# y's low part ahead of the slab's load on GpSimd, and the one-output product group first: a convolution attention kernel on one Trainium2 core

## The chip, the core and the metric

The kernel runs on one NeuronCore of one Trainium2 chip. The core has TensorE (PE, matrix products), VectorE (DVE), ScalarE (ACT), GpSimd (POOL) and SyncE (SP), each with a queue of its own, and 16 DMA engines that all queues share. The metric is the device time of one execution in microseconds (us), as the median of several runs.

## The reference

The input x is 2 images of 256 x 256 positions with 256 channels. The layer is an attention over 3 x 3 windows with stride 2, on the group-normalised x, added to x:

```python
x = x + _L0_conv_ref(_gn(x), attn_w, attn_b, conv_w, proj_w, proj_b)

pooled = xb.reshape(B, C, h, s, w, s).mean(axis=(3, 5))        # 2 x 2 mean
a = softmax((pooled @ attn_w.T + attn_b) * scale, axis=-1)     # 8 heads, 9 x 9 per position
cols = _unfold(v_in, k, pad, s)                                # 3 x 3 windows, stride 2
v = jnp.einsum('blpi,poi->blpo', v, Wp)                        # one 256 x 256 product per tap
o = jnp.einsum('bnlpq,bnlqd->bnlpd', a, v)                     # attention inside a window
y = _fold(o, (H, W), k, pad, s)                                # overlapping windows add up
y = y @ proj_w.T + proj_b
```

## The kernel before

Each image has 128 columns of windows, so the main work is 256 equal steps `t`, one window column each. Before them lies a pass over x for the statistics of the group norm. Each engine runs its own stream `step(t)` (written out for the first and last steps, and as loops of 60 steps in between), and the streams meet at semaphores. An engine works several steps ahead for its early stages: GpSimd in step `t` prepares the slab of column `t + 5` and x of column `t + 3` while it finishes column `t`.

Float32 precision comes from splitting each operand into a high part (rounded, by ScalarE) and a low part (the rest, by GpSimd), and adding three products. So `x_hi`/`x_lo`, `pooled_hi`/`pooled_lo` and `y_hi`/`y_lo` come in pairs.

What one step does, engine by engine:

- TensorE: `combine` (attention times v, into `psc`, L528), `project(t - 1, 1)`, the slab's transposition and the logits, then the products of v in five groups, `v_group(t + 2, 0)` to `(t + 2, 4)` (L485), with `project(t, 0)` (L538) between the third and the fourth. The groups take turns on two PSUM banks of `psv`. Group i from 2 on waits until ScalarE has taken out all of group i - 2; the table `EV` gives that count. Groups 0 and 1 hold three outputs of 256 columns together, groups 2 to 4 two outputs each.
- ScalarE: `x_hi`, its half of the copies of v to the window layout (`move_v`, DMAs issued on its queue, L251), `y_hi` (L646), the pooled slab (L637, L641), then the evacuations of the five groups (L618 for groups 0 and 1, L622 and L624 for the rest) with the softmax's exponential (L630) between.
- VectorE: y's accumulation from `psc` (`y_out`), the softmax, and `res_add` (L776), which adds the projected column to the residual tile `res`.
- SyncE: stores the probabilities (L311), issues its half of `move_v`, loads x (L304), and loads the probabilities in the layout for `combine` (14 DMAs, L324).
- GpSimd: loads the residual tile `res` (`load_res`, L414), `x_lo` (L383), `less_mean` (L378), `sum_slab` (two additions, L399 and L402), `load_slab` (L394, 512 KB of x for the next step's `sum_slab`), `y_lo` (L388), `store_res` (L432, 512 KB of the result of column `t - 1`), `bias_res` (L421).

`res` has two buffers, so `load_res(t)` waits until the store of column `t - 2`, issued one step before, has landed (`s_rs`). `load_slab` waits for the second addition of `sum_slab` before it (`s_pa`), since the slab has one buffer. `y_lo` waits for `y_hi` (`s_yh`) and for `res_add(t - 1, 1)` (`s_ra`). `project(t, 0)` on TensorE waits for `y_lo` (`s_yl`). All three of GpSimd's 512 KB transfers of a step (residual, slab, result) go through GpSimd's one DMA queue, q0 in the profile; SyncE's are on q1 and ScalarE's on q10.

Of the kernel before, what the change touches and what calls it, by code (L numbers as in the profile page):

```python
# [23 lines left out]
KP = Q * (GT + 1)  # L24
YR = NG * GR
BANKS = ((0, 3), (3, 6), (6, 8), (8, 10))
EV = (2, 3, 5, 7, 9)
VD = 16 * NG
AD = 16 * (GT + 1)
SM = 6  # L30
# [23 lines left out]
def lin(t, k, m=0):  # L54

    return k * t + m if isinstance(t, int) else (BODY * k) * t.i + (k * t.c + m)
# [7 lines left out]
def ring(t, n):  # L64
    return (t if isinstance(t, int) else t.c) % n


def image(t):
    return (t if isinstance(t, int) else t.c) // J


def present(t):
    return (not isinstance(t, int)) or 0 <= t < NT
# [27 lines left out]
def build(nc, x, conv_wt, attn_wt, attn_b, proj_wt, proj_b, avg_m, ident_m, out):  # L101
    with ExitStack() as ctx:
# [121 lines left out]
        def wait(eng, s, v):  # L224
            if isinstance(v, int) and v <= 0:
                return
            eng.wait_ge(s, v)  # L227
# [15 lines left out]
        def move_v(eng, t, first, last):  # L243
            k, r = ring(t, 2), ring(t, 3)

            wait(eng, s_vev, lin(t, EV[-1], EV[-1]))
            for g in range(first, last):
# [5 lines left out]
        def y_columns(t):  # L253

            k = ring(t, 2)
            return y3[:, :, 0:2 + k:1 + k, 1:1 + 2 * P]
# [98 lines left out]
        def _(pool):  # L355
# [30 lines left out]
            def y_lo(t):  # L386
                wait(pool, s_yh, lin(t, 1, 1))
                nc.gpsimd.tensor_tensor(yl[:], y_columns(t), yh[:].bitcast(F32), ALU.subtract).then_inc(s_yl, 1)  # L388

            def load_slab(t):  # L390
                b = image(t)
                wait(pool, s_pa, lin(t, 2))
                src = x[b].rearrange("(i e) w c -> i e (w c)", e=2)[:, :, bass.ds(lin(t, 2 * C, -2 * C * J * b), 2 * C)]
                pool.dma_start(slab[:], src).then_inc(s_sl, 16)  # L394
# [39 lines left out]
            def step(t):  # L434
                if present(t):
                    load_res(t)
                if present(t + 3):
                    x_lo(t + 3)
                if present(t + 4):
                    less_mean(t + 4)  # L440
                if present(t + 5):
                    sum_slab(t + 5)
                if present(t + 6):
                    load_slab(t + 6)
                if present(t + -1):
                    wait(pool, s_ra, lin(t, 2))
                if present(t):
                    y_lo(t)
                if present(t + -1):
                    store_res(t + -1)  # L450
                if present(t):
                    bias_res(t)
# [16 lines left out]
        def _(pe):  # L469
# [7 lines left out]
            def product(t, bank, at, row, ki, n):  # L477

                k = ring(t, 2)
                first = (ODD - 1, 0, ODD)[ki]  # L480
                kj = slice(0, 2) if n == 2 else slice(2, 3)
                terms = [(x_part, w_part, a) for a in range(2)
                         for x_part, w_part in ((xl, wvh), (xh, wvl), (xh, wvh))]
                for m, (x_part, w_part, a) in enumerate(terms):
                    last = nc.tensor.matmul(psv[:, bank, at * C:(at + n) * C],  # L485
                                            x_part[:, k, 2 * a + row, first:first + P],
                                            w_part[:, a, ki, kj].rearrange("p j c -> p (j c)"),
                                            start=(m == 0), stop=(m == len(terms) - 1))
                return last

            def v_group(t, i):
                bank = (ring(t, 2) + i) % 2
                if i == 0:
                    wait(pe, s_lo, lin(t, 1, 1))
                wait(pe, s_vev, lin(t, 9, EV[i - 2]) if i >= 2 else lin(t, 9, EV[3 + i] - 9))
                if i == 0:
                    product(t, bank, 0, 0, 0, 1)
                    last = product(t, bank, 1, 0, 1, 1)
                elif i == 1:
                    last = product(t, bank, 0, 0, 2, 1)  # L500
                else:
                    last = product(t, bank, 0, 1, i - 2, 2)
                last.then_inc(s_vmm, 1)
# [83 lines left out]
            for h in range(2):  # L587
                last = column_products(0, h, h)
            last.then_inc(s_pj, 1)

        @block.scalar
        def _(act):
            act.wait_ge(s_w2, 16)
            nc.scalar.activation(wvh[:], wvt, ACT.Copy).then_inc(s_wh, 1)
            act.wait_ge(s_w4, 16)
            nc.scalar.activation(wph[:], wpt, ACT.Copy).then_inc(s_wph, 1)
            act.wait_ge(s_w3, 16)
            nc.scalar.activation(wah[:], wat, ACT.Copy).then_inc(s_wah, 1)
            for b in range(B):
                act.wait_ge(s_st, STAT_STEPS * b + 6)  # L600
                nc.scalar.activation(gstd, gstd, ACT.Sqrt).then_inc(s_sta, 1)

            def x_hi(t):
                k = ring(t, 2)
                wait(act, s_xm, lin(t, 1, 1))
                wait(act, s_vmm, lin(t, 5, -5))
                nc.scalar.activation(halves(xh, k), by_parity(k), ACT.Copy).then_inc(s_xh, 1)  # L607

            def v_out(t, i):
                k, bank = ring(t, 3), (ring(t, 2) + i) % 2  # L610
                b = image(t)
                wait(act, s_vmm, lin(t, 5, i + 1))
                if i == 2:
                    wait(act, s_vg[ring(t, 2)], pairs(t, VD))
                if i < 2:
                    for n in range(2 - i):
                        ki = 2 * i + n
                        nc.scalar.activation(vtok[:, k, 3 * ki + 1], psv[:, bank, n * C:(n + 1) * C], ACT.Copy,  # L618
                                             scale=vscale[:, b, ki:ki + 1]).then_inc(s_vev, 1)
                else:  # L620
                    ki = i - 2
                    nc.scalar.activation(vtok[:, k, 3 * ki + 2], psv[:, bank, 0:C], ACT.Copy,  # L622
                                         scale=vscale[:, b, ki:ki + 1]).then_inc(s_vev, 1)
                    nc.scalar.activation(vtok[:, (k + 1) % 3, 3 * ki], psv[:, bank, C:2 * C], ACT.Copy,  # L624
                                         scale=vzero[:] if is_last(t) else vscale[:, b, ki:ki + 1]).then_inc(s_vev, 1)

            def exp(t):
                k = ring(t, 2)
                wait(act, s_sm, lin(t, SM, 3))
                nc.scalar.activation(tl[:], tl[:], ACT.Exp, scale=SCALE).then_inc(s_exp, 1)  # L630

            def pool_out(t):
                b = image(t)
                wait(act, s_um, lin(t, 1, 1))
                wait(act, s_l, lin(t, 1))
                for a in range(2):
                    last = nc.scalar.activation(psx[:, a * P:(a + 1) * P], psx[:, a * P:(a + 1) * P], ACT.Identity,  # L637
                                                scale=pscale[:, b, a:a + 1], bias=pbias[:, b, a:a + 1])
                last.then_inc(s_pu, 1)
                wait(act, s_pu, lin(t, 1, 1))  # L640
                nc.scalar.activation(ph[:], psx[:, 0:2 * P].rearrange("p (a i) -> p a i", a=2), ACT.Copy).then_inc(s_ph, 1)  # L641

            def y_hi(t):
                wait(act, s_pj, lin(t, 2))
                wait(act, s_ye, lin(t, 4, 4))
                nc.scalar.activation(yh[:], y_columns(t), ACT.Copy).then_inc(s_yh, 1)  # L646

            act.wait_ge(s_ps, 3)
            act.wait_ge(s_zero, ZEROED)

            def step(t):
                here, ahead = present(t), present(t + 2)
                if present(t + 3):
                    x_hi(t + 3)
                if present(t + 1):
                    move_v(act, t + 1, NG // 2, NG)
                if here:
                    y_hi(t)
                if present(t + 4):
                    pool_out(t + 4)  # L660
                if ahead:
                    v_out(t + 2, 0)
                    v_out(t + 2, 1)
                if present(t + 3):
                    exp(t + 3)
                if ahead:
                    v_out(t + 2, 2)
                    v_out(t + 2, 3)
                    v_out(t + 2, 4)

            run(act, step)
            act.wait_ge(s_pj, 2 * NT)
            nc.scalar.activation(yh[:, :, 1], y3[:, :, 1, 1:1 + 2 * P], ACT.Copy).then_inc(s_yh, 1)
# [151 lines left out]
```

## Time and profile before

| | us |
|---|---|
| median of 3 runs | 4922.3 |
| lowest and highest run | 4918.07 and 4926.19 |
| profiled execution, its time | 4911.98 |
| its span, first to last instruction | 4910.4 |

| engine | busy us | share of the span |
|---|---|---|
| PE (matmul) | 4148.9 | 84% |
| POOL | 3408.3 | 69% |
| DVE | 2996.4 | 61% |
| ACT | 1951.9 | 40% |

The DMA engines move 240 GB/s over the span: q1 (SyncE) takes 41.2% of their time, q0 (GpSimd) 24.1%, q10 (ScalarE) 13.8%.

The profile has one execution. A busy share is the share of the span in which the engine ran an instruction. TensorE's matmuls overlap, so its share says how closely they follow each other and not how near it is to its peak. A wait is put down to the event that released it. The chain that ended last follows, from the last instruction back, what released each one, and so names what sets the time.

### The profile page before, as it was taken

Reading aid. Unit: us, or ns where it says so; the run is one execution under the profiler, and the core shown is the slowest. Engines: PE = TensorE matmul, PEld = TensorE weight load, DVE = VectorE, ACT = ScalarE, POOL = GpSimd, SP = SyncE. Lnnn points to the kernel's source line nnn. Section 1 sums busy time; section 2 is a strip of 40 time slices with the busy share of each in tenths; the row PEclk is TensorE's granted clock in tenths of the full one; section 3 lists DMA queues with packets and bytes.
Section 4 is the critical chain, followed back from the end, with each engine's and each line's share of the span. In section 5 each row is a group of like instructions: output and inputs, shape, how many; then the busy total and the mean of one; then the engine's idle time right before and its main releaser. Section 6 shows DMA issues by size and latency. Waiting matters only on the chain.

```text
span 4910.4 us, 154696 instructions
## 1 busy us (share of the span) xinstructions
PE 4148.9 (84%) x59924; PEld 3627.1 (74%) x59924; DVE 2996.4 (61%) x5456; ACT 1951.9 (40%) x3849; POOL 3408.3 (69%) x2322
## 2 busy tenths in 40 slices
PE   0002999999999999999999999999999999999998
PEld 0002888888887888888888888788888888888887
DVE  8997555555555655555555556555655555656554
ACT  0001444444444444444444444444444444444443
POOL 0002777777777777777777777777777777777775
PEclk9999999999999999999999999999999999999999
DMA  9784888887787888888888888888887788888885
GB/s 373 312 366 163 232 233 237 238 236 232 233 233 231 235 234 232 241 231 236 237 236 240 233 240 237 231 232 233 240 240 232 237 237 239 235 233 241 234 236 171
DMA packets 1000864, 1180.74 MB, mean 240 GB/s; under 512 B 416580, under 2 KB 863944, under 8 KB 995784
## 3 DMA queue, kind: packets, MB, share of 16 engines
q1 hardware_dynamic: 715400, 607.59, 41.2%
q0 software_dynamic: 110656, 402.70, 24.1%
q10 hardware_dynamic: 174080, 160.50, 13.8%
q8 instruction: 487, 7.98, 0.7%
q14 instruction: 241, 1.97, 0.1%
HBM read 627.02 MB, written 220.18 MB: 173 GB/s over the span
## 4 chain that ended last, share of the span: by engine, by line
POOL 41%; DMA 31%; issue 18%; DVE 4%; PE 3%; POOLq 1%; ACTq 1%; ACT 1%; DVEq 0%; SPq 0%
DMA out_y<-res 27%; POOL yl L388 11%; POOL xraw L378 10%; POOL xl L383 7%; POOL slab L399 6%; DMA agvg<-in_x 4%; POOL sums L402 4%; POOL res L414 2%; PE psv L485 1%; DVE slab L683 1%; DVE res L683 1%; ACTq L251 1%; PE psp L538 1%; POOLq L227 1%; POOL slab L394 1%
## 5 line engine op out<-in xcount | busy, mean ns | idle before, releaser
L485 PE MATMUL psv<-wvh,xl 128*128 128x256 f32 (+1 forms) x3072 | 1071.9, 349 | 130.3 <-ACT vtok L618 130.3
L528 PE MATMUL psc<-agvg 126*32 126x78 f32 x40960 | 1108.4, 252 | 29.4 <-issue 6.9
L528 PEld LDWEIGHTS psc<-agvg 126*32 126x32 f32 x40960 | 986.9, 112 | 182.7 <-issue 100.3
L485 PE MATMUL psv<-wvl,xh 128*128 128x256 f32 (+1 forms) x3072 | 1043.0, 340 | 0.0
L485 PE MATMUL psv<-wvh,xh 128*128 128x256 f32 (+1 forms) x3072 | 1040.0, 339 | 0.0
L646 ACT ACTIVATE yh<-y 128x1024 fp32r<-128x1024 f32 x256 | 273.1, 1067 | 1427.1 <-issue 1198.3
L767 DVE TENSOR_TENSOR y<-psc,y 128x156 f32<-128x156 f32 x1016 | 298.6, 294 | 797.3 <-PE psc L528 786.9
L485 PEld LDWEIGHTS psv<-wvh,xl 128*128 128x128 f32 x3072 | 580.5, 189 | 231.1 <-ACT vtok L618 182.8
L538 PE MATMUL psp<-wph,yl 128*128 128x256 f32 x2052 | 628.6, 306 | 142.2 <-POOL yl L388 136.2
L622 ACT ACTIVATE vtok<-psv,vscale 128x256 f32<-128x256 f32 x768 | 364.4, 474 | 912.9 <-PE psv L485 906.8
L414 POOL DMA_DIRECT2D res<-in_x x254 | 183.6, 723 | 750.4 <-DMA out_y<-res 720.2
L383 POOL TENSOR_TENSOR xl<-xraw,xh 128x1024 fp32r<-128x1024 f32 x256 | 624.3, 2439 | 82.4 <-ACT xh L607 77.9
L776 DVE TENSOR_TENSOR res<-psp,res 128x512 f32<-128x512 f32 (+1 forms) x512 | 353.6, 691 | 507.4 <-PE psp L538 265.9
L388 POOL TENSOR_TENSOR yl<-y,yh 128x1024 fp32r<-128x1024 f32 x256 | 612.0, 2391 | 35.0 <-ACT yh L646 29.7
L485 PEld LDWEIGHTS psv<-wvh,xh 128*128 128x128 f32 x3072 | 580.0, 189 | 73.2
L421 POOL TENSOR_TENSOR res<-res,pb 128x1024 f32<-128x1024 f32 (+1 forms) x256 | 616.1, 2407 | 5.5
L485 PEld LDWEIGHTS psv<-wvl,xh 128*128 128x128 f32 x3072 | 580.6, 189 | 45.5
L538 PEld LDWEIGHTS psp<-wph,yl 128*128 128x128 f32 x2052 | 385.9, 188 | 288.5 <-POOL yl L388 224.2
L538 PE MATMUL psp<-wph,yh 128*128 128x256 f32 x2052 | 575.0, 280 | 0.0
L538 PE MATMUL psp<-wpl,yh 128*128 128x256 f32 x2052 | 574.6, 280 | 0.0
L394 POOL DMA_DIRECT2D slab<-in_x x256 | 185.2, 723 | 553.9 <-DVE vtok L708 384.6
L378 POOL TENSOR_TENSOR xraw<-xraw,gmean 128x1024 f32<-128x1024 f32 x256 | 507.4, 1982 | 0.0
(81 smaller groups left out, 7143.9 us busy)
## 6 DMA issues: line engine op xcount, KB each, us to landing
agvg<-in_x SPq DMA_DIRECT2D x32, 4096.0 KB, 12.1
slab<-in_x POOLq DMA_DIRECT2D x256, 512.0 KB, 6.1
xraw<-in_x SPq DMA_DIRECT2D x512, 256.0 KB, 4.4
res<-in_x POOLq DMA_DIRECT2D x254, 512.0 KB
out_y<-res POOLq DMA_DIRECT2D x254, 512.0 KB, 5.4
agvg<-vtok ACTq DMA_DIRECT2D x1024, 126.0 KB
agvg<-vtok SPq DMA_DIRECT2D x1024, 126.0 KB
scr_probs<-tl SPq DMA_DIRECT2D x256, 324.0 KB
```

Source lines behind the costliest of these rows:

```text
L378: nc.gpsimd.tensor_tensor(cols, cols, mean, ALU.subtract).then_inc(s_xm, 1)
L383: nc.gpsimd.tensor_tensor(halves(xl, k), by_parity(k), halves(xh, k).bitcast(F32), ALU.subtract).then_inc(s_lo, 1)
L388: nc.gpsimd.tensor_tensor(yl[:], y_columns(t), yh[:].bitcast(F32), ALU.subtract).then_inc(s_yl, 1)
L399: nc.gpsimd.tensor_tensor(slab[:, 0], slab[:, 0], slab[:, 1], ALU.add).then_inc(s_pa, 1)
L414: pool.dma_start(res[:, k], columns(x, t)).then_inc(s_rl[k], 16)
L421: nc.gpsimd.tensor_tensor(tile, tile, pb[:].unsqueeze(1).unsqueeze(1).broadcast_to([P, 2, n, C]), ALU.add).then_inc(s_rb, 1)
L485: last = nc.tensor.matmul(psv[:, bank, at * C:(at + n) * C], x_part[:, k, 2 * a + row, first:first + P], w_part[:, a, ki, kj].rearrange("p ...
L528: last = nc.tensor.matmul(psc[part, s % 2, n // 4, 3 * GR * (g - g0):3 * GR * (g - g0 + 1)], vg[0:KP, k, g, n * HD:(n + 1) * HD], probs[:, n],
L538: last = nc.tensor.matmul(psp[:, into], y_part[:, a, 1 - n, h * P:(h + 1) * P], w_part[:, a], start=(m == 0), stop=(m == len(terms) - 1))
L622: nc.scalar.activation(vtok[:, k, 3 * ki + 2], psv[:, bank, 0:C], ACT.Copy, scale=vscale[:, b, ki:ki + 1]).then_inc(s_vev, 1)
L767: nc.vector.tensor_tensor(y3[:, :, 1 + k, rows], y[:, :, 0], y3[:, :, 1 + k, rows], ALU.add)
L776: nc.vector.tensor_tensor(tile, psp[:, 2 - n:], tile, ALU.add).then_inc(s_ra, 1)
```

## The change

Two edits.

On GpSimd, `y_lo(t)` and the wait for `res_add(t - 1, 1)` that belongs to it stand ahead of `load_slab(t + 6)`. The slab's load is now issued between `y_lo` and `store_res`.

On TensorE, the first group of v (i = 0) holds one output (tap row 2) and the second (i = 1) two (tap rows 0 and 1), where it was two and one. `EV[0]` becomes 1, so group 2 waits for one evacuation. ScalarE takes out one output after group 0 and two after group 1; where these evacuations stand among its other instructions stays.

```diff
-EV = (2, 3, 5, 7, 9)
+EV = (1, 3, 5, 7, 9)
...
                 if present(t + 5):
                     sum_slab(t + 5)
-                if present(t + 6):
-                    load_slab(t + 6)
                 if present(t + -1):
                     wait(pool, s_ra, lin(t, 2))
                 if present(t):
                     y_lo(t)
+                if present(t + 6):
+                    load_slab(t + 6)
                 if present(t + -1):
                     store_res(t + -1)
...
                 if i == 0:
+                    last = product(t, bank, 0, 0, 2, 1)
+                elif i == 1:
                     product(t, bank, 0, 0, 0, 1)
                     last = product(t, bank, 1, 0, 1, 1)
-                elif i == 1:
-                    last = product(t, bank, 0, 0, 2, 1)
...
                 if i < 2:
-                    for n in range(2 - i):
-                        ki = 2 * i + n
+                    for n in range(1 + i):
+                        ki = 2 - 2 * i + n
```

GpSimd's queue in one step of the written-out part, from the slab's second addition to the next step's residual load, before (ISA and REGISTER_ALU are the sequencer's address work; a wait stands at the row that holds it):

```order
L402 TENSOR_TENSOR sums<-slab 128x256 [waits s_slab_summed]
L227 REGISTER_ALU
L394 ISA [waits s_slab_summed]
L394 DMA slab<-in_x 128x2x512
L227 REGISTER_ALU
L388 TENSOR_TENSOR yl<-y,yh 128x1024 [waits s_y_hi,s_res_added]
L432 DMA out_y<-res 128x2x512
L421 TENSOR_TENSOR res<-res,pb 128x1024 [waits s_res_loaded1]
L414 ISA [waits s_res_stored0]
L414 DMA res<-in_x 128x2x512
```

The same place after the change:

```order
L402 TENSOR_TENSOR sums<-slab 128x256 [waits s_slab_summed]
L227 REGISTER_ALU
L388 TENSOR_TENSOR yl<-y,yh 128x1024 [waits s_y_hi,s_res_added]
L227 REGISTER_ALU
L394 ISA [waits s_slab_summed]
L394 DMA slab<-in_x 128x2x512
L432 DMA out_y<-res 128x2x512
L421 TENSOR_TENSOR res<-res,pb 128x1024 [waits s_res_loaded1]
L414 ISA [waits s_res_stored0]
L414 DMA res<-in_x 128x2x512
```

Two DMAs on the one queue, the slab's load and the result's store, now follow each other with nothing between; before, `y_lo` stood between them.

ScalarE's queue around the evacuations of the first two groups, before:

```order
L641 ACTIVATE ph<-psx 128x256 [waits s_pooled_evacuated]
L227 REGISTER_ALU
L618 ACTIVATE vtok<-psv,vscale 128x256 [waits s_v_products]
L618 ACTIVATE vtok<-psv,vscale 128x256
L227 REGISTER_ALU
L618 ACTIVATE vtok<-psv,vscale 128x256 [waits s_v_products]
L227 REGISTER_ALU
L630 ACTIVATE tl<-tl 128x648 [waits s_softmax_steps]
```

And after the change:

```order
L641 ACTIVATE ph<-psx 128x256 [waits s_pooled_evacuated]
L227 REGISTER_ALU
L618 ACTIVATE vtok<-psv,vscale 128x256 [waits s_v_products]
L227 REGISTER_ALU
L618 ACTIVATE vtok<-psv,vscale 128x256 [waits s_v_products]
L618 ACTIVATE vtok<-psv,vscale 128x256
L227 REGISTER_ALU
L630 ACTIVATE tl<-tl 128x648 [waits s_softmax_steps]
```

One evacuation instead of two stands behind the first wait for products, and two behind the second. The orders of VectorE and SyncE are the same in both kernels.

## Rows read from the trace of the kernel before

**Rows 1.** The page: the chain that ended last, by engine and by line.
```profile
POOL 41%; DMA 31%; issue 18%; DVE 4%; PE 3%; POOLq 1%; ACTq 1%; ACT 1%; DVEq 0%; SPq 0%
DMA out_y<-res 27%; POOL yl L388 11%; POOL xraw L378 10%; POOL xl L383 7%; POOL slab L399 6%; DMA agvg<-in_x 4%; POOL sums L402 4%; POOL res L414 2%; PE psv L485 1%; DVE slab L683 1%; DVE res L683 1%; ACTq L251 1%; PE psp L538 1%; POOLq L227 1%; POOL slab L394 1%
```

**Rows 2.** Waits, 560 to 4790 us: who waited for whom, total us, times, longest.
```profile
POOL res L414 <- DMA out_y<-res: 702.5, 237, 5.0
...
PE psp L538 <- POOL yl L388: 126.9, 193, 3.1
...
PE psv L485 <- ACT vtok L618: 121.4, 245, 2.2
...
POOL xl L383 <- ACT xh L607: 46.5, 82, 4.1
POOL slab L394 <- ACT yh L646: 40.3, 62, 0.9
```

**Rows 3.** Timeline of POOL, one step: start us, duration us, instruction, [idle before].
```profile
3008.45 0.72 POOL L414 DMA_DIRECT2D res<-in_x  x1 [2.60 <-DMA out_y<-res]
3009.36 2.42 POOL L383 TENSOR_TENSOR xl<-xraw,xh 128x1024 fp32r<-128x1024 f32 x1 [0.19 <-ACT xh L607]
...
3015.05 0.74 POOL L402 TENSOR_TENSOR sums<-slab 128x256 f32<-128x256 f32 x1
3016.44 0.72 POOL L394 DMA_DIRECT2D slab<-in_x  x1 [0.65 <-POOL sums L402]
3017.18 2.41 POOL L388 TENSOR_TENSOR yl<-y,yh 128x1024 fp32r<-128x1024 f32 x1
3019.50 0.74 POOL L432 DMA_DIRECT2D out_y<-res  x1
...
3025.59 0.72 POOL L414 DMA_DIRECT2D res<-in_x  x1 [2.92 <-DMA out_y<-res]
```

**Rows 4.** DMA issues of that step, 3008 to 3025 us: x count, KB, us to landing.
```profile
slab<-in_x POOLq DMA_DIRECT2D x1, 512.0 KB, 6.2
out_y<-res POOLq DMA_DIRECT2D x1, 512.0 KB, 5.4
```

**Rows 5.** The same of a slow step, 4738 to 4755 us.
```profile
slab<-in_x POOLq DMA_DIRECT2D x1, 512.0 KB, 7.2
out_y<-res POOLq DMA_DIRECT2D x1, 512.0 KB, 6.6
```

**Rows 6.** The same of a quick step, 4772 to 4788 us.
```profile
slab<-in_x POOLq DMA_DIRECT2D x1, 512.0 KB, 5.1
out_y<-res POOLq DMA_DIRECT2D x1, 512.0 KB, 4.8
```

**Rows 7.** Landings of L394 and then L432 in the steady part, 560 to 4790 us.
```profile
DMA to landing us min/median/max: 4.6/6.1/8.1
...
DMA to landing us min/median/max: 3.8/5.4/7.5
```

**Rows 8.** L394's landings at 420 to 470 us (no store), L432's at 4810 to 4890 us (no slab).
```profile
DMA to landing us min/median/max: 4.0/4.1/4.9
...
DMA to landing us min/median/max: 3.2/3.4/5.1
```

**Rows 9.** Timeline of PE, then ACT, in the step of rows 3.
```profile
3017.66 0.50 PE L485 MATMUL psv<-wvh,xl 128*128 128x512 f32 x1 [0.22 <-ACT vtok L618]
...
3019.64 0.39 PE L538 MATMUL psp<-wph,yl 128*128 128x256 f32 x1 [0.32 <-POOL yl L388]
...
3016.77 1.20 ACT L618 ACTIVATE vtok<-psv,vscale 128x256 f32<-128x256 f32 x3
3018.63 0.75 ACT L630 ACTIVATE tl<-tl 128x648 f32<-128x648 f32 x1 [0.66 <-DVE tl L744]
```

**Rows 10.** Timeline of SP in the same step: when q1's transfers are issued.
```profile
3015.16 1.51 SPq L304 DMA_DIRECT2D xraw<-in_x  x2
3016.78 5.95 SPq L324 DMA_DIRECT2D agvg<-scr_probs  x14
```

## Prediction, written before the changed kernel ran

> **What bounds the kernel now.** I read first the chain that ended last [rows 1]: GpSimd's instructions hold 41% of it and the landing of the result's store, `out_y<-res`, 27%; TensorE, busy for 84% of the span, holds 3%. So I looked next at GpSimd's waits [rows 2]: 237 times its residual load (L414) stands for a store to land, 702.5 us in all, or 2.96 us a time. The timeline of one step [rows 3] shows this as a ring that closes on itself: the residual load starts at 3008.45, GpSimd works down to the issue of the store at 3019.50 (11.05 us), the store takes 5.4 us to land [rows 4], and 0.65 us later the next residual load starts, at 3025.59. Together 17.1 us, which is the step: 245 steps in the 4230 us of rows 2 are 17.27 each. Nothing of TensorE lies on the ring. The reader should see that **the ring is made of GpSimd's issue order and of one DMA's landing**, and that a change pays only if it shortens one of the two.
>
> TensorE runs close behind. It waits for `y_lo` for 126.9 us and for ScalarE's evacuation of v for 121.4 us [rows 2], 0.52 and 0.50 us a step. Without these its own work would fit a step of 17.27 - 1.02 = 16.25 us. That is the floor under everything below, 245 x 1.02 = 250 us less than now.
>
> **The change, part by part.**
>
> *Product groups.* The same 18 products run, and three evacuations. Before, group 2 stands 0.22 us for ScalarE [rows 9], because the first group's two evacuations, in the block of three at 3016.77, come late. With one output first, that single evacuation, a third of the block's 1.20 us, ends near 3017.2, and the bank is free when the second group's products end at 3017.44 (3017.66 less the wait of 0.22); the 0.50 us a step go. The two evacuations after the second group end two thirds of 1.20 us behind that, near 3018.3, later than the block's present end of 3017.97, but the exponential behind them starts at 3018.63 because VectorE is what it waits for. So they cost nothing; without that cover it would be 0.3 us for the softmax. The gain on TensorE costs or gives nothing in time either: the cover is GpSimd's ring, and TensorE only waits longer for `y_lo`. Were the ring not there, this part alone would give 245 x 0.50 = 122 us.
>
> *`y_lo` ahead of the slab's load.* Three terms on the ring, by the step of rows 3.
>
> First, issue. The slab's load starts 0.65 us after the additions end at 3015.79, since its address work waits for them on the sequencer. From there to the store's issue at 3019.50 are 3.71 us. After the change `y_lo` (2.41 us) starts at once, the address work runs beneath it, then comes the slab's load, 0.74 us to the next start, then the store: 3.15 us. **-0.56 us.** The store's own address work lies beneath the slab's load. `y_lo` needs `y_hi` earlier; TensorE, which sets when `y_hi` comes, is released 1.4 us earlier by `y_lo` (its end moves from 3019.59 to 3018.20), so I cost this at nothing (a rival below prices it).
>
> Second, `x_lo`'s wait for ScalarE's `x_hi`: 46.5 us over 245 steps [rows 2], 0.19 in the step shown. ScalarE follows TensorE's last group, which moves 1.4 us ahead with `y_lo`. **-0.19 us**, and zero at worst.
>
> Third, the landing of the store. The load and the store are 512 KB each and go through one queue, q0. Before, the store is issued 3.06 us behind the load, after it 0.74 us. Compare three steps [rows 4, 5, 6]: the load lands in 6.2, 7.2 and 5.1 us and the store in 5.4, 6.6 and 4.8. With 3.06 us between the issues the store lands 2.3, 2.5 and 2.8 us behind the load, and by the medians of the steady part [rows 7] 3.06 + 5.4 - 6.1 = 2.4. The store's landing goes along with the load's over a spread of 2 us, and with no load ahead of it the median is 3.4 [rows 8]. I read this as a store that already stands partly behind the load, so that bringing it closer brings its data no closer. No row shows two such transfers 0.74 us apart, so bounds: from above, the load still takes 6.1 and the store lands 2.4 behind it, 6.1 + 2.4 - 0.74 = 7.76 us after its issue, +2.36; from below, the longest landing without a load ahead, 5.1 [rows 8], -0.3. I take the load at 5.1, as in the quick step [rows 6], because the hardware queues' traffic is tied to TensorE's and ScalarE's progress and moves ahead by 1.4 us while the load moves back by 1.8 (from 3016.44 to 3018.20): the loads of x that SyncE issues at 3015.16 [rows 10] will be through by then, though its 14 loads of probabilities will not. So 5.1 + 2.4 - 0.74 = 6.76 us, **+1.36 us.**
>
> What the row shows is a distance of 2.3 to 2.8 us between the two landings. [...]
>
> *Sum.* -0.56 - 0.19 + 1.36 = +0.61 us a step, x 245 = +149 us. The last six steps have no slab's load and do not change; the few written-out steps in the middle have a smaller address gap, which is worth under 5 us. The profiled execution took 4911.98 us, 10.3 (0.2%) under the median of 4922.3; I add to the median: **5071 us**, 3.0% slower. If the -0.19 fails, 5118.
>
> **The rivals.**
>
> *The queue is clear by then, and the kernel gets faster.* The ring breaks even at a landing of 5.4 + 0.75 = 6.15 us. If the load, with its neighbours gone, lands as at the start of the loop, 4.1 us [rows 8], the store lands 4.1 + 2.4 - 0.74 = 5.76 after its issue, the sum is -0.39 us and the time 4827 us. At the lower bound the ring would fall by 1.05 us, beneath TensorE's 16.25, and the time would stop near 4672. For it: a store with nothing ahead lands in 3.4 us, so much of its 5.4 is the neighbours'. Against: in the steady part no load landed under 4.6 [rows 7], and those at 4.1 had almost no traffic beside them.
>
> The Trainium skill's DMA: Bandwidth & Descriptors, Anatomy of one DMA, gives a DMA as a fixed 2.0 us, mostly completion, plus its bytes at 436 GB/s; 512 KB are 3.2 us by it, and the 3.2 to 3.4 us of the lone stores [rows 8] agree. By that rule an estimate for the second of two is 1.2 us behind the first, which with the load at 5.1 gives a landing of 5.56 and some 4777 us; the 2.3 to 2.8 us of rows 4 to 6 are against it.
>
> *Fully behind, with nothing relieved.* The load stays at 6.1 us: +2.36 - 0.75 = +1.61 us, 5317 us. For it: the probability loads (SyncE's queue, 3016.78 to 3022.73 [rows 10]) now meet both transfers. Against: a longer step spreads the same bytes over more time.
>
> *`y_lo` stands for `y_hi`, and holds the load and the store behind it.* In 62 steps `y_hi` is named as what ended the gap after the additions [rows 2], 40.3 us in all. If each costs its 0.65 us, 5111 us. Against: TensorE comes earlier.
>
> *It cancels.* The three terms are of like size and the ring is left where it was, 4922 us.
>
> **How the numbers follow.** Forecast (a landing of 6.2 to 7.3 us; its own range 4950 to 5190): 0.54. Clear queue: 0.22. Fully behind: 0.14. `y_hi` stall: 0.05. Cancelled: 0.05. The likeliest time is 5071. The range of 4830 to 5220 leaves out half of the clear queue and most of what lies fully behind, 2 in 10. A change of 0.2% is about the least that a measurement of this kernel can tell from none. Faster 0.22, same 0.05, slower 0.73.
>
> **What would show it.** Right: `y_lo` starts where the additions end, with no gap of 0.65 us left ahead of the slab's load; load and store 0.74 us apart; the store's landing at a median near 6.8 us and the load's near 5.1; the residual load's wait at 2.96 + 1.36 = 4.3 us a step, some 1060 us; TensorE's wait for the evacuation of v gone, and its wait for `y_lo` grown to 17.88 - 16.25 = 1.6 us, some 400 us; `x_lo`'s wait gone. Wrong: a median landing of the store under 6.15 us, with the kernel faster; or the residual load no longer waiting for the store, with TensorE on the chain.

## The result, and the profile after

The changed kernel takes 4863.24 us (median of 4 runs, 4855.22 to 4870.91), the kernel before 4921.66 us beside it: a ratio of 0.9891, with a 95% interval of 0.9872 to 0.9909. It is 58 us faster, where 149 us slower was forecast. The profiled execution took 4870.91 us, 41 us under the profiled one of before; the medians are further apart because that one lay under the median of before and this one over the median of after.

The waits of the changed kernel, 560 to 4740 us (who waited for whom: total us, times, longest):

```profile
POOL res L414 <- DMA out_y<-res: 803.3, 221, 5.5
...
PE psp L538 <- POOL yl L388: 164.7, 155, 4.1
...
PE psv L485 <- ACT vtok L618: 49.0, 92, 1.2
...
POOL yl L388 <- ACT yh L646: 10.1, 12, 6.7
POOL xl L383 <- ACT xh L607: 8.3, 10, 1.8
```

Against [rows 2], the residual load waits longer for the store, 3.63 us a time instead of 2.96; `x_lo`'s wait is nearly gone (46.5 to 8.3 us), and TensorE's wait for the evacuation of v fell from 121.4 to 49.0 us and became a longer wait for `y_lo`, 164.7 us instead of 126.9. `y_lo` itself hardly waits for `y_hi`, 10.1 us in all.

One step of GpSimd in the changed kernel, as a timeline, chosen because its length (17.02 us) and its load's landing (5.1 us) are near the steady part's:

```profile
3376.07 0.72 POOL L414 DMA_DIRECT2D res<-in_x  x1 [3.76 <-DMA out_y<-res]
3376.82 2.45 POOL L383 TENSOR_TENSOR xl<-xraw,xh 128x1024 fp32r<-128x1024 f32 x1
...
3382.53 0.74 POOL L402 TENSOR_TENSOR sums<-slab 128x256 f32<-128x256 f32 x1
3383.23 2.39 POOL L388 TENSOR_TENSOR yl<-y,yh 128x1024 fp32r<-128x1024 f32 x1
3385.55 0.72 POOL L394 DMA_DIRECT2D slab<-in_x  x1
3386.27 0.73 POOL L432 DMA_DIRECT2D out_y<-res  x1
...
3393.09 0.72 POOL L414 DMA_DIRECT2D res<-in_x  x1 [3.67 <-DMA out_y<-res]
```

Against [rows 3]: the gap of 0.65 us ahead of the slab's load is gone, and from the end of the additions (3383.27) to the store's issue are 3.00 us instead of 3.71. The load and the store are 0.72 us apart. The store's landing stands in the chain of this step:

```profile
3386.27 6.19 DMA out_y<-res
```

It was 5.4 us [rows 4]. For the steady part the store's landing follows from the idle time of the residual load (times | busy, mean ns | idle before):

```profile
L414 POOL DMA_DIRECT2D res<-in_x x243 | 175.8, 723 | 899.0 <-DMA out_y<-res 803.3 <-issue 95.8
```

The same group in the kernel before, 560 to 4790 us:

```profile
L414 POOL DMA_DIRECT2D res<-in_x x244 | 176.3, 723 | 732.7 <-DMA out_y<-res 702.5 <-issue 30.2
```

That is 3.70 us a step against 3.00. The store's issue and `bias_res` ahead of it take 3.15 us, and 0.65 us of address work follow the landing [rows 3], so the store lands 3.15 + 3.70 - 0.65 = 6.2 us after its issue, where the same working gives 5.5 for the kernel before. These are means. The pieces of the chain that name the store agree: 200 of them between 560 and 4760 us have a mean of 6.2 and a median of 6.1 us, against 5.5 and 5.4 before. The slab's load lands sooner than before, at a median of 5.0 us against 6.1 [rows 7]:

```profile
DMA to landing us min/median/max: 4.5/5.0/6.6
```

So the store now lands 6.2 + 0.72 - 5.0 = 1.9 us behind the load; in the step shown it is 1.8. The chain that ended last still runs through GpSimd and the store:

```profile
POOL 34%; DMA 30%; issue 22%; PE 5%; DVE 4%; ACTq 3%; ACT 2%; POOLq 1%; DVEq 0%; SPq 0%
```

### The profile page after: what moved, and what is told of

Same layout as the page of the kernel before. It is cut to its first block, busy times and chain, and to the rows that moved or that the text cites. A ratio compares the mean times of both kernels' runs of the same rounds, so it can differ in the third digit from the quotient of the medians.

```text
span 4869.4 us, 154696 instructions
## 1 busy us (share of the span) xinstructions
PE 4129.6 (85%) x59924; PEld 3639.3 (75%) x59924; DVE 2998.5 (62%) x5456; ACT 1947.5 (40%) x3849; POOL 3399.2 (70%) x2322
## 4 chain that ended last, share of the span: by engine, by line
POOL 34%; DMA 30%; issue 22%; PE 5%; DVE 4%; ACTq 3%; ACT 2%; POOLq 1%; DVEq 0%; SPq 0%
DMA out_y<-res 26%; POOL xl L383 11%; POOL xraw L378 9%; POOL slab L399 6%; DMA agvg<-in_x 4%; ACTq L251 3%; POOL slab L394 3%; PE psv L485 3%; POOL yl L388 2%; PE psp L538 1%; DVE slab L683 1%; DVE res L683 1%; POOL res L421 1%; POOL res L414 1%; POOL sums L402 1%
## 5 line engine op out<-in xcount | busy, mean ns | idle before, releaser
L528 PE MATMUL psc<-agvg 126*32 126x78 f32 x40960 | 1113.1, 252 | 41.8 <-issue 14.8
L394 POOL DMA_DIRECT2D slab<-in_x x256 | 185.5, 725 | 387.1 <-DVE vtok L708 385.6
```

Source lines behind the costliest of these rows:

```text
L528: last = nc.tensor.matmul(psc[part, s % 2, n // 4, 3 * GR * (g - g0):3 * GR * (g - g0 + 1)], vg[0:KP, k, g, n * HD:(n + 1) * HD], probs[:, n],
```

## The experiments

**Each edit alone.** The first takes the groups of the changed kernel with GpSimd's order of before, the second the reverse.

```diff
 e1_groups_only (from the changed kernel)
+                if present(t + 6):
+                    load_slab(t + 6)
                 if present(t + -1):
                     wait(pool, s_ra, lin(t, 2))
                 if present(t):
                     y_lo(t)
-                if present(t + 6):
-                    load_slab(t + 6)
```

> Only the group order on TensorE is changed; GpSimd's order is that of before. Ring theory (GpSimd's issue order plus the store's landing set the step): the wait of TensorE for the evacuation of v (121 us in the steady part) nearly goes and turns into a longer wait for y_lo; the store's landing stays at a median of 5.4 us; at most x_lo's wait (46 us) is won, so 4880 to 4922 us. TensorE theory (the gain of the change came from the groups): 4863 us or less, and the residual load's wait for the store falls.

> Only y_lo is moved ahead of the slab's load; the groups are those of before. Ring theory: the whole gain is here, 4850 to 4880 us, the store issued 0.73 us behind the slab's load and landing about 6.2 us after its issue. TensorE theory: no gain, 4915 us or more.

The groups alone: 4914.87 us, a ratio of 0.9998 (0.9983 to 1.0012). `y_lo` alone: 4863.93 us, 0.9901 (0.9875 to 0.9927). The whole gain is `y_lo`'s. TensorE's waits with the groups alone, 560 to 4790 us, then the store's landing there:

```profile
PE psp L538 <- POOL yl L388: 226.3, 236, 3.7
PE psv L485 <- ACT vtok L618: 34.4, 75, 1.6
...
DMA to landing us min/median/max: 3.4/5.4/7.5
```

TensorE won 87 us at the evacuations and lost 99 us at `y_lo` [rows 2]; the store lands as before. One wait has turned into another.

**The slab's load behind the store.** If the ring is the bound and the load ahead of the store on their queue makes the landing long, the load belongs behind the store.

```diff
 e3_slab_behind_store (from the changed kernel)
-                if present(t + 6):
-                    load_slab(t + 6)
                 if present(t + -1):
                     store_res(t + -1)
+                if present(t + 6):
+                    load_slab(t + 6)
```

> The slab's load is issued behind the result's store (y_lo, store, load). Ring theory: with nothing ahead of it on its queue the store lands 3.4 to 4.7 us after its issue, the ring shrinks to some 9.6 + 4.2 + 0.6 = 14.4 us, under TensorE's own 16.25, and the time falls to 4670 to 4740 us with TensorE on the chain. Saturation theory (the DMA engines' total load sets the landing, whatever stands ahead in the queue): the landing stays over 5.4 us and the time within 1% of 4863 us.

4582.87 us, 0.9324 (0.9301 to 0.9346), below the 4670 to 4740 expected. The store's issue, the load's and the next residual load in one step, then the store's landings and the group of `x_lo` (560 to 4500 us), then the chain that ended last:

```profile
3014.57 0.73 POOL L432 DMA_DIRECT2D out_y<-res  x1
3015.29 0.72 POOL L394 DMA_DIRECT2D slab<-in_x  x1
...
3019.07 0.72 POOL L414 DMA_DIRECT2D res<-in_x  x1 [0.63 <-DMA out_y<-res]
```

```profile
DMA to landing us min/median/max: 3.4/4.1/5.9
```

```profile
L383 POOL TENSOR_TENSOR xl<-xraw,xh 128x1024 fp32r<-128x1024 f32 x247 | 599.8, 2428 | 395.5 <-ACT xh L607 395.4
```

```profile
PE 82%; DVE 7%; DMA 4%; issue 4%; ACTq 1%; ACT 1%; POOL 0%; DVEq 0%; SPq 0%; POOLq 0%
```

The same bytes move in each step, and the store lands in 4.1 us instead of 6.2. The ring has left the chain, and TensorE holds 82% of it; 247 steps of `x_lo` in 3940 us are 15.95 us each. The rival of a landing set by the DMA engines' total load falls.

The same order with the groups of before:

> The slab's load behind the store, as in the run before it, but with the groups of before (two outputs first). With GpSimd's ring no longer setting the step, TensorE does, and the wait for the evacuation of v (0.50 us a step in the kernel before) is on the chain: ring theory 4583 + 245 x 0.50 = 4705 us, within 40 us. If the groups don't matter in any order of GpSimd's queue: 4583 us.

4697.58 us, 0.9556 (0.9539 to 0.9572), 115 us over the run with the new groups; the forecast was 122. TensorE's wait is back on the path (chain, where ScalarE's share rises from 1% to 4%, then waits from 560 to 4500 us):

```profile
PE 79%; DVE 6%; issue 6%; DMA 4%; ACT 4%; ACTq 0%; DVEq 0%; POOL 0%; SPq 0%; POOLq 0%
```

```profile
PE psv L485 <- ACT vtok L618: 53.2, 241, 0.8
```

So the group edit is worth 115 us once the ring no longer covers it, and nothing before that. The size fits better than its parts: this wait is 0.22 us a step here and not the 0.50 of [rows 2], where 115 us are 0.47. The weight loads ahead of these matmuls (the profile's PEld rows) wait 102.5 us for the same evacuations, 0.43 us a step.

The load one place further back, behind `bias_res`:

> The slab's load one place further back, behind bias_res. The store's landing is as with the load behind the store (4.1 us), and TensorE is the bound, so 4583 us within 0.3%; if the load now lands too late for the next step's first addition, GpSimd waits for it and the time rises.

4642.67 us, 0.9430 (0.9403 to 0.9458), 60 us over the load right behind the store. The expectation of 0.3% missed. The store lands at 4.1 us again (560 to 4400 us):

```profile
DMA to landing us min/median/max: 3.2/4.1/6.1
```

TensorE is still the chain's main part (78%), and no wait of GpSimd for the slab shows. From 560 to 4400 us `y_lo` waits 55.1 us for `y_hi` instead of 21.1, and TensorE's matmuls wait 78 us in all instead of 39. What makes them wait, and so what costs the 60 us, was not settled.

**Distance between load and store.**

```diff
 e8_bias_between (from the changed kernel)
                 if present(t + 6):
                     load_slab(t + 6)
+                if present(t):
+                    bias_res(t)
                 if present(t + -1):
                     store_res(t + -1)
-                if present(t):
-                    bias_res(t)
```

> bias_res is put between the slab's load and the store, so the store is issued about 3.1 us behind the load, as in the kernel before, but y_lo stays ahead of both. Theory that the store lands a fixed stretch behind the load: load landing 5.1, store about 1.8 behind it, so 3.8 to 4.1 us after its own issue, and 4840 to 4900 us. Neighbour theory (the other queues set the store's landing, 5.4 us after its issue as before): the ring grows by about 1.5 us a step, 5200 us or more.

5038.23 us, 1.0251 (1.0229 to 1.0273): between the two times expected, so neither theory holds. The residual load's idle time and the slab load's landings, 560 to 4700 us:

```profile
L414 POOL DMA_DIRECT2D res<-in_x x232 | 167.6, 723 | 1025.9 <-DMA out_y<-res 980.5 <-issue 45.4
```

```profile
DMA to landing us min/median/max: 4.1/4.6/6.9
```

The residual load now follows the store at once, so the landing is 0.73 + 1025.9 / 232 - 0.65 = 4.5 us. With the load landing at 4.6 and the issues 3.1 us apart, the store is 3.0 us behind the load: at the same distance as in the kernel before it was 2.4. The stretch is not fixed. The time follows from the ring: `bias_res`, 2.4 us, now lies on it ahead of the store, and the landing gives back 6.2 - 4.5 = 1.7 us, so 0.7 us a step stay; the run takes 175 us more than the changed kernel.

**The load's data taken away.** From the second load on, 32 of the 512 KB are moved.

```diff
 e5_after_small_load, e6_before_small_load
-                src = x[b].rearrange(...)[:, :, bass.ds(lin(t, 2 * C, -2 * C * J * b), 2 * C)]
-                pool.dma_start(slab[:], src).then_inc(s_sl, 16)
+                n = 2 * C if isinstance(t, int) and t == 0 else C // 8
+                src = x[b].rearrange(...)[:, :, bass.ds(lin(t, 2 * C, -2 * C * J * b), n)]
+                pool.dma_start(slab[:, :, 0:n], src).then_inc(s_sl, 16)
```

> The changed kernel with the slab's load cut to a sixteenth (32 of 512 KB, from the second load on; the pooled means, and so the attention, are left wrong). Issue and semaphores stay, 0.73 us between load and store. Queue theory (the load's data ahead on the queue made the store's landing 6.1 us): the landing falls to 3.4 to 4.4 us and the time to TensorE's floor, 4570 to 4680 us. Neighbour theory (SyncE's and ScalarE's transfers made it): it stays over 5 us.

> The kernel before with the slab's load cut to a sixteenth in the same way, 3.1 us ahead of the store. Queue theory of the prediction (the store at 5.4 us already stands behind the load's data): the landing falls to 3.4 to 4.2 us, the ring to 15.5 us, and the time to TensorE's floor near 4670 us. Neighbour theory (load and store were late together because the same other transfers held both): the landing stays at 4.9 us or more and the time over 4780 us.

The changed kernel with the small load: 4559.25 us in one run, just under the 4570 expected. The kernel before with it: 4825.8 us in one run. The store's landings (its line is L433 here), 560 to 4500 us, first with `y_lo` ahead, then in the order of before:

```profile
DMA to landing us min/median/max: 3.3/3.8/6.3
```

```profile
DMA to landing us min/median/max: 3.2/3.4/5.8
```

In the order of before the load's data made 5.4 - 3.4 = 2.0 us of the landing; in the changed order it makes 6.2 - 3.8 = 2.4 us (2.3 by the median of 6.1). The neighbour theory, which had the landing stay at 4.9 or more, falls. But the second time is far from the 4670 us expected. GpSimd's step in it, TensorE's first matmul behind `y_lo`, and ScalarE's last evacuations and `x_hi` (L608 here):

```profile
3002.61 0.72 POOL L415 DMA_DIRECT2D res<-in_x  x1 [0.85 <-DMA out_y<-res]
3005.23 2.44 POOL L383 TENSOR_TENSOR xl<-xraw,xh 128x1024 fp32r<-128x1024 f32 x1 [1.90 <-ACT xh L608]
...
3013.06 2.39 POOL L388 TENSOR_TENSOR yl<-y,yh 128x1024 fp32r<-128x1024 f32 x1
...
3022.04 2.42 POOL L383 TENSOR_TENSOR xl<-xraw,xh 128x1024 fp32r<-128x1024 f32 x1 [1.95 <-ACT xh L608]
...
3015.51 0.38 PE L539 MATMUL psp<-wph,yl 128*128 128x256 f32 x1 [0.36 <-POOL yl L388]
...
3020.06 0.47 ACT L623 ACTIVATE vtok<-psv,vscale 128x256 f32<-128x256 f32 x1 [0.55 <-PE psv L486]
...
3020.78 1.17 ACT L608 ACTIVATE xh<-xraw 128x1024 fp32r<-128x1024 f32 x1
```

With the store out of the way, GpSimd waits 1.9 us for `x_hi`, and this closes another ring: `x_lo` starts at 3005.23, `y_lo` ends 10.2 us later at 3015.45, TensorE's `project` (3015.51), last groups and their evacuations follow, `x_hi` ends 6.5 us later at 3021.95, and the next `x_lo` starts at 3022.04. That is 16.8 us a step, only half a microsecond under the ring of the store. The page's chain for this run does not follow this ring (ACT 1%, PE 3%): it has the gap ahead of `x_lo` under issue, 31% in all. So the ring is read from the timeline, and the run with the new groups beside it tests it:

> The kernel before with the slab's load cut to a sixteenth (pooled means left wrong) and the new groups; y_lo stays behind the load. Second-ring theory (y_lo's end, TensorE's project and last two groups, their evacuations, x_hi, x_lo and GpSimd's work down to y_lo make 10.2 + 6.5 + 0.1 = 16.8 us, and the first three groups are not in it): the time stays at 4826 us within 25, the wait for the evacuation of v turns into a longer one for y_lo. TensorE-floor theory: 115 us less, 4710 us.

4812.16 us, 0.9798 (0.9769 to 0.9827), 14 us under the single run without them, not 115. TensorE's waits, 560 to 4700 us, with the groups of before and then with the new ones:

```profile
PE psp L539 <- POOL yl L388: 81.0, 202, 1.8
PE psv L486 <- ACT vtok L619: 56.7, 245, 0.8
```

```profile
PE psp L539 <- POOL yl L388: 185.6, 227, 2.3
...
PE psv L486 <- ACT vtok L619: 2.5, 7, 0.7
```

Again one wait turns into the other, and the ring through `x_hi` keeps its length: `x_lo` waits for `x_hi` 423.2 us in 239 waits with the groups of before and 438.6 in 243 with the new ones. The changed kernel with the small load differs from this run by `y_lo`'s place alone and takes 4559 us in its one run: with the store's ring out of the way, moving `y_lo` is worth 253 us, as it shortens this second ring.

Last, the small load with `bias_res` between:

> bias_res between load and store, with the load cut to a sixteenth (pooled means left wrong); with the full load the store landed 4.65 us after its issue there. If the load's data held it even 3.1 us ahead: 3.4 to 3.6 us now. If SyncE's store of the probabilities and its loads held it: 4.3 us or more still.

4865.88 us in one run; the residual load's idle time, 560 to 4700 us:

```profile
L415 POOL DMA_DIRECT2D res<-in_x x241 | 174.1, 722 | 905.6 <-DMA out_y<-res 856.7 <-issue 48.9
```

The landing is 0.73 + 905.6 / 241 - 0.65 = 3.8 us, between the two expected bands and nearer the first. With the full load it was 4.5 by the same working, not the 4.65 of the expectation. So the load's data costs the store 0.7 us here, where in the kernel before it cost 2.0, with the same 3.1 us between the issues. One thing that differs is SyncE: in the steps read, its loads of x are issued 3.6 us or more ahead of the slab's load, against 1.3 in the kernel before [rows 3 and 10].

## Why the prediction was wrong, point by point

**The bound was right.** GpSimd's ring with the store's landing sets the step; taking it away put TensorE on the chain and won 333 us.

**The groups: right in time, not in the wait.** No time while the ring covers them (0.9998), and 115 us where 122 were forecast once it doesn't. But the wait for the evacuation of v was to be gone, and 49.0 us of it stay. That 115 came so close to 122 has some luck in it, since the matmuls' wait without the cover is 0.22 us a step and not the 0.50 that the 122 came from.

**Issue: right in kind, somewhat small.** -0.56 forecast, 3.71 to 3.00 us measured, -0.71.

**`x_lo`'s wait: right.** -0.19 forecast, -0.16 measured (46.5 us over 245 steps to 8.3 over 244).

**The landing: the step that failed.** The prediction took the load at 5.1 us, and it is 5.0. It then added 2.4 us from the load's landing to the store's, as a stretch that the store keeps at any distance ("bringing it closer brings its data no closer"), and got 6.76 us, +1.36. The stretch measured 1.9 with the issues 0.72 us apart, and the landing 6.2, +0.70 against the 5.5 that the same working gives for the kernel before. Of the 0.66 us that the term was too large, 0.5 are the stretch; the load's landing and the base (the median of 5.4 for a mean of 5.5) are some 0.1 each.

The load's data does hold the store, by 2.0 us before and 2.4 after, as far as one run of each small load shows. But a distance between landings is not the price of a queue. Without the load's data the store of before would land 3.06 + 3.4 - 6.1 = 0.4 us behind the load's landing; the changed one 0.72 + 3.8 - 5.0 = -0.5, so ahead of it; and with `bias_res` between 3.1 + 3.8 - 4.6 = 2.3 behind. These parts come from the distance of the issues, and the first went when the two were brought together. The runs do not show what makes the load's data itself cost 2.0, 2.4 or 0.7 us; that the other queues' transfers do is a guess that was not tested. That load and store were late in the same steps [rows 4 to 6] does not say how much of it was a queue and how much a common cause.

[Rows 8] were read wrongly too. The stores at 3.4 us were not alone on the DMA engines: from 4810 to 4890 us q1 took 27.8% of their time and q10 14.8%. What these stores lacked is the load ahead of them on their own queue, so "much of its 5.4 is the neighbours'" is not what the rows show. The small load in the order of before says the same: the store lands in 3.4 us with q1 at 39.0% and q10 at 14.8% (560 to 4500 us), much as with the full load (38.1% and 15.3%). Nor had the loads at 4.1 us "almost no traffic beside them": q1 took 26.5% from 420 to 470 us.

With the measured terms the sum closes: -0.71 - 0.16 + 0.70 = -0.17 us a step, times 245 = -42 us, and the two spans differ by 41. The break-even was +0.75, so 0.66 us in one term turned the sign. The rival of the clear queue had the side right, though not its reason: the load landed at 5.0 us and not at 4.1, and the store came closer behind it.

The Trainium skill, DMA: Bandwidth & Descriptors, Anatomy of one DMA, puts the fixed part of a DMA at 2.0 us and the rest at 436 GB/s; an estimate by these figures has the second of two 1.2 us behind the first. The 1.8 to 1.9 us measured lie above that and below my 2.4, with SyncE's transfers on the same engines (q1 took 38.4% of their time from 3385.3 to 3393 us of the changed kernel). The Trainium skill, DMA: Bandwidth & Descriptors, Queues, rings and completion order, has each DMA engine consume descriptors in ring order, though a later one may finish its write before an earlier one. The store that lands 2 us sooner with the load behind it agrees with the order.

**The floor was wrong twice.** I put TensorE's own step at 16.25 us under everything. With the load behind the store a step takes 15.95 us, so taking the two waits of matmul rows off the step understated what TensorE could give back. The weight loads' rows have 214.2 and 171.6 us for the same two waits in the kernel before (560 to 4790 us), 1.57 us a step, which would put the floor at 15.7; the measured step lies between the two. And between this floor and the store's ring lay the second ring through `x_hi`, 16.8 us, which I had not seen because in the kernel before it shows as a mere 0.19 us of `x_lo`'s wait. Moving `y_lo` takes 1.4 us out of it; with `y_lo` left behind the load it would have stopped any gain at half a microsecond a step.

**The rival of `y_hi`: did not happen.** 10.1 us in all.

## What to carry to other kernels

Where a ring closes through one DMA's landing, try issuing that DMA ahead of the other transfers of its queue: here the same load in three places gave 4922, 4863 and 4583 us. Then try each place behind it, since one place further back gave 4643. Two landings that move together don't give the price of moving them: cut one transfer to a sixteenth and see what the other does. Before a wait is called the bound, look for the next ring under it, since a wait of 0.2 us can be a second ring nearly as long as the first; and where two terms of like size have opposite signs, the sign is only as good as the larger one's price.

## What the hardware showed that I had not expected

A 512 KB store behind a 512 KB load on one GpSimd queue lands 1.8 to 1.9 us after the load when they are issued 0.72 us apart, and 2.4 or 3.0 us after it at 3.1 us; what makes the last two differ was not tested. The slab's load, with nothing issued on its own queue in the 8 us ahead of it, lands in 6.1, 5.0 or 4.6 us at three places of the step.
